# Layer-norm scales taken without 1/den, one-column operations in another form, and a new order of calls, in a four-block graph network kernel

## Chip, cores and metric

The kernel runs on the 8 cores of one Trainium2 chip. Each core has 8 of the 64 graphs and all the weights, and no core talks to another. The metric is the device time of the slowest core, in microseconds (us). The kernel before takes 416.99 us (median of 3 runs, 415.75 to 417.35).

## The reference

Four graph blocks follow each other on x (64 graphs x 128 nodes x 384). Each block's output is added to x and the sum is layer-normed. Cut to what matters here:

```python
def _layernorm(x, eps=1e-05): return (x - mean(x)) / sqrt(var(x) + eps)

# block 0 and 2: attention with 12 heads (2 also has an output projection)
# block 1, two layers s = 0, 1 (DIGCN):
a = softmax(h @ h.T / sqrt(D)); delta = a * adj
attn = delta / (sum(delta) + 1e-10)
ctx = (attn*upper) @ (h@wl) + diag(attn)*(h@ws) + (attn*lower) @ (h@wr)
h = relu((ctx - mean(ctx)) / sqrt(var(ctx) + 1e-12) * g + beta)
# block 3, two layers:
u = masked mix of h @ (h@W_left).T and h @ (h@W_right).T
d = exp(u) * adj; attention = d / (sum(d) + 1e-10)
ctx = attention @ (h @ W_lin)
h = relu((ctx - mean(ctx)) / (c*sqrt(var(ctx)) + 0.001) * a + b)     # c*c = D/(D-1)
# after each block
x = _layernorm(x + block(x))
```

## The kernel before

A core's 8 graphs are 4 pairs, and a pair is treated as two halves g = 0, 1 of 128 nodes. The number k names pair and block group: k = 0 to 3 are the four pairs in blocks 0 and 1, k = 4 to 7 the same pairs in blocks 2 and 3; s is the layer within block 1 or 3. So `context3(7, 1, 1)` is the last pair, last layer, second half. Matrices are multiplied in three products of high and low parts (`split_matmul`, L103 to L105).

There is one program for each engine. Each is a list of calls written out one by one, and the order of that list is the order on the engine; nothing is scheduled at run time. Engines meet through semaphores: each call waits at its head for what it reads, and a call that waits holds up everything behind it in its list. An engine also waits for its own results, through the helper `Chain`. On TensorE (PE) `transpose_x`, `project_q`, `project_k`, `project_v`, `head_scores` (L563), `transpose_probs` (L571), `heads_product` (L582) and `turn_heads` (L591) are the attention; `transpose_h` (L630), `left_right`, `scores3`, `linear3`, `transpose_delta3` (L717) and `context3` (L725) are block 3.

The layer norm of a context never divides the context by its denominator den: the unscaled context is normed, and its scale is corrected. Before, that correction is made with inv = 1/den: VectorE (DVE) makes den, inv (L1868, L1978) and inv squared (L1873, L1983), then the variance times inv squared (`ln_var`, L1919, L1996). In block 1 GpSimd (POOL) takes ln_var to the power -0.5 (L2808) and multiplies it by inv (L2811). In block 3 POOL takes the square root (`sigma`, L2849), and DVE makes sigma_eps (L2004), its reciprocal (L2007), the product with inv (`ln_scale`, L2009) and the shift (L2014).

The norm after each block is DVE `add_residual` (L1814), `y_stats` (L1819), `y_aggregate` (L1826), then POOL `y_norm`: y_vareps (L2781), y_rstd (L2785), y_scaled_mean (L2788), y_shift (L2791); then ScalarE (ACT) `normalise` (L1229). The last half is finished by DVE (`finish`, L1833). In the last pair's block 3 `centre_last` (L2030) and `scale_shift_last` (L2039) replace ACT's and POOL's work on the context. POOL also has `linear_bias3` (L2832), `apply_gain` (L2820) and `apply_shift` (L2825).

At the start, the weights Wq arrive in three chunks; ACT's `split_first_high` (L1156) and DVE's `split_first_low` (L1687) split each, and `x_high` (L1173) and `x_low` (L1707) split the turned x. The bias rows of block 0 arrive later and free `scale_biases` (L1700), behind which ACT's first `q_out` (L1185) stands.

Of the kernel before, what the change touches and what calls it, by code (L numbers as in the profile page):

```python
# [9 lines left out]
ALU = mybir.AluOpType  # L10
# [4 lines left out]
P = 128  # L15
# [11 lines left out]
DIGCN_EPS = 1e-12  # L27
SIGMA_EPS = 0.001
# [80 lines left out]
class Core:  # L109


    def __init__(self, nc, ctx):
# [22 lines left out]
        self.minus_one = sb("minus_one", [P, 1])  # L135
# [9 lines left out]
        self.y_scaled_mean = sb("y_scaled_mean", [P, 2])  # L145
# [46 lines left out]
        self.inv = sb("inv", [P, 2, 2])  # L192
        self.inv_squared = sb("inv_squared", [P, 2, 2])
# [5 lines left out]
        self.sigma_inv = sb("sigma_inv", [P, 2, 2])  # L199
# [69 lines left out]
        self.inv_ready = both("inv_ready")  # L269
# [227 lines left out]
def tensor_program(pe, core):  # L497
# [310 lines left out]
    heads_product(1, 1)  # L808
    similarity(0, 0, 1)
    turn_heads(1, 1)  # L810
    project_v(3, 0)
    linear(0, 0, 0, 2)
    transpose_probs(2, 0, 2)
    transpose_probs(2, 1, 0)
    transpose_delta(0, 0, 0)
    linear(0, 0, 1, 0)
    transpose_probs(2, 1, 1)
    transpose_h(1, 0, 0)
    context(0, 0, 0)
# [3 lines left out]
    linear(0, 0, 1, 2)  # L823
    similarity(1, 0, 0)
    turn_heads(2, 0)
    context(0, 0, 1)
    project_q(3, 2)
    linear(1, 0, 0, 0)
    linear(1, 0, 0, 1)
    transpose_h(1, 0, 1)  # L830
# [15 lines left out]
    linear(0, 1, 0, 0)  # L846
    turn_heads(2, 1)
    transpose_h(2, 0, 0)
    linear(0, 1, 0, 1)
    similarity(2, 0, 0)  # L850
    linear(1, 0, 1, 2)
    transpose_delta(1, 0, 1)
    linear(2, 0, 0, 0)
    similarity(0, 1, 0)
    context(1, 0, 1)
    linear(2, 0, 0, 1)
    similarity(0, 1, 1)
# [2224 lines left out]
```

## Time and profile before

| what | value |
|---|---|
| median of 3 runs | 416.99 us (415.75 to 417.35) |
| the profiled execution | 416.66 us, of which the slowest core's span 414.9 us |
| slowest core and the others | core 0: 414.9 us; cores 1 to 7: 410.8 to 411.9 us |
| PE, weight load | 391.9 us busy (94%), 360.2 us (87%) |
| DVE, ACT, POOL | 310.5 us (75%), 234.7 us (57%), 185.6 us (45%) |

An engine is busy while a compute instruction of it runs. The span is from the first to the last instruction of a core; the 1.76 us by which the execution is longer lie around it. [...] "Idle before" in a row is how long the engine had nothing before that instruction, and the name behind the arrow is what ended it.

### The profile page before, as it was taken

What the parts mean: (1) busy time and instruction counts of PE and PEld (TensorE: products, weight loads), DVE (VectorE), ACT (ScalarE), POOL (GpSimd) and SP (SyncE); (2) the same over time, 40 slices, a digit from 0 to 9 for tenths busy, and PEclk for the clock granted to TensorE, in tenths of its full rate; (3) what the DMA queues carried; (4) which work ended last, traced back from release to release, by engine and by line L of the source; (5) the groups of instructions that cost most, each with busy time, mean ns of one, the idle gap of its engine ahead of it and who ended that gap; (6) DMA issues with size and microseconds to landing.
All of it is one profiled execution on the core that took longest, in us unless ns stands there. A gap on an engine that the chain in (4) does not pass through costs nothing.

```text
span 414.9 us, 9601 instructions; the slowest of 8 cores (410.8 to 414.9 us)
## 1 busy us (share of the span) xinstructions
PE 391.9 (94%) x3218; PEld 360.2 (87%) x3218; DVE 310.5 (75%) x1173; ACT 234.7 (57%) x729; POOL 185.6 (45%) x311
## 2 busy tenths in 40 slices
PE   5899999999999999999999999999999999999870
PEld 4789899989998998999998989998999999999750
DVE  2262778568888987978998988778766764689886
ACT  3358698739724633322638888749784453353542
POOL 2122330535434475457736440140615371763986
PEclk8789999999999999999999999999999999999996
DMA  6996032100310000211010530010100000000112
GB/s 152 242 127 180 2 99 83 57 2 3 114 58 2 2 0 0 62 54 58 1 59 2 129 103 2 2 57 3 58 2 2 13 2 2 13 2 1 40 39 77
DMA packets 15216, 19.75 MB, mean 48 GB/s; under 512 B 1344, under 2 KB 15168, under 8 KB 15168
## 3 DMA queue, kind: packets, MB, share of 16 engines
q1 hardware_dynamic: 15168, 19.14, 17.1%
q8 instruction: 26, 0.43, 0.4%
q14 instruction: 22, 0.18, 0.1%
HBM read 17.57 MB, written 1.57 MB: 46 GB/s over the span
## 4 chain that ended last, share of the span: by engine, by line
PE 84%; DVE 3%; POOL 3%; DMA 3%; issue 2%; ACT 2%; SPq 1%; DVEq 0%; ACTq 0%; POOLq 0%
PE psum L103 20%; PE psum L105 18%; PE psum L104 18%; PE psum L571 5%; PE psum L668 5%; PE psum L563 3%; DMA v_bias<-in_L_gnn_bv_dram 3%; PE psum L582 3%; PE psum L638 3%; PE psum L630 2%; PE psum L725 2%; PE psum L591 1%; PE psum L515 1%; PE psum L600 1%; POOL y_rstd L2785 1%
## 5 line engine op out<-in xcount | busy, mean ns | idle before, releaser
L1198 ACT ACTIVATE probs<-scores,neg_max 128x128 f32<-128x128 f32 x192 | 74.4, 397 | 10.5 <-DVE neg_max L1743 10.5
L103 PE MATMUL psum<-high,hT_low 128*128 128x384 f32 x192 | 69.3, 361 | 0.0
L105 PE MATMUL psum<-high,hT_high 128*128 128x384 f32 x192 | 64.6, 336 | 0.0
L104 PE MATMUL psum<-low,hT_high 128*128 128x384 f32 x192 | 64.5, 336 | 0.0
L1743 DVE CUSTOM_DVE_ANT_0 scores<-psum,edge_bias 128x128 f32<-128x128 f32 x192 | 42.5, 285 | 10.3 <-issue 5.7
L103 PE MATMUL psum<-xT_high,low 128*128 128x256 f32 x144 | 44.4, 308 | 3.2 <-DVE low L1687 2.8
L104 PE MATMUL psum<-xT_low,high 128*128 128x256 f32 x144 | 41.7, 289 | 0.0
L2820 POOL TENSOR_TENSOR z<-z,gain 128x384 f32<-128x384 f32 x28 | 29.3, 1050 | 27.7 <-DVE z L1924 16.0
L105 PE MATMUL psum<-xT_high,high 128*128 128x256 f32 x144 | 41.6, 289 | 0.0
L103 PE MATMUL psum<-hT_high,low 128*128 128x256 f32 x144 | 41.5, 288 | 0.1
L104 PE MATMUL psum<-hT_low,high 128*128 128x256 f32 x144 | 40.1, 279 | 0.0
L105 PE MATMUL psum<-hT_high,high 128*128 128x256 f32 x144 | 40.1, 279 | 0.0
L103 PEld LDWEIGHTS psum<-high,hT_low 128*128 128x128 f32 x192 | 36.1, 188 | 2.5 <-issue 0.8
L1198 ACT ACTIVATION_READ_ACCUMULATOR probs<-scores,neg_max 128x1 f32 x192 | 37.6, 196 | 0.0
L104 PEld LDWEIGHTS psum<-low,hT_high 128*128 128x128 f32 x192 | 36.2, 189 | 0.9
L105 PEld LDWEIGHTS psum<-high,hT_high 128*128 128x128 f32 x192 | 36.1, 188 | 0.0
L103 PEld LDWEIGHTS psum<-xT_high,low 128*128 128x128 f32 x144 | 28.4, 197 | 4.9 <-DVE xT_low L1707 3.5
L1895 DVE TENSOR_TENSOR linear<-psum,bias 128x384 f32<-128x384 f32 x48 | 25.7, 548 | 6.9 <-PE psum L105 5.8
L1229 ACT ACTIVATE x<-y,y_shift,y_rstd 128x384 f32<-128x384 f32 x30 | 21.1, 704 | 16.1 <-POOL y_shift L2791 16.1
L2825 POOL TENSOR_TENSOR z<-z,shift 128x384 f32<-128x384 f32 x28 | 29.4, 1052 | 1.3
L104 PEld LDWEIGHTS psum<-xT_low,high 128*128 128x128 f32 x144 | 28.5, 198 | 0.3
L105 PEld LDWEIGHTS psum<-xT_high,high 128*128 128x128 f32 x144 | 28.3, 197 | 0.0
(162 smaller groups left out, 1113.3 us busy)
## 6 DMA issues: line engine op xcount, KB each, us to landing
out_dram<-x SPq DMA_DIRECT2D x8, 192.0 KB, 1.9
x<-in_x_dram SPq DMA_DIRECT2D x1, 1152.0 KB, 18.2
raw<-in_L_gnn_WlT_dram SPq DMA_DIRECT2D x2, 576.0 KB, 6.5
raw<-in_L_gnn_WsT_dram SPq DMA_DIRECT2D x2, 576.0 KB, 6.2
raw<-in_L_gnn_WrT_dram SPq DMA_DIRECT2D x2, 576.0 KB, 4.5
raw<-in_L_gnn_W_leftT_dram SPq DMA_DIRECT2D x2, 576.0 KB, 5.4
raw<-in_L_gnn_W_rightT_dram SPq DMA_DIRECT2D x2, 576.0 KB, 3.9
raw<-in_L_gnn_W_linT_dram SPq DMA_DIRECT2D x2, 576.0 KB, 6.1
```

The source lines that it names most:

```text
L103: pe.matmul(out, sl, mh, start=(i == 0), stop=False)
L104: pe.matmul(out, sh, ml, start=False, stop=False)
L105: last = pe.matmul(out, sh, mh, start=False, stop=(i == n - 1))
L563: mm = pe.matmul(ps[:, i, c * P:(c + 1) * P], core.qT[rows, c, tok], core.kT[rows, c, tok], start=True, stop=True)
L571: mm = pe.transpose(ps[:, b, i * P:(i + 1) * P], core.probs[:, g, 4 * b + i, :], ident[:, :])
L668: mm = pe.matmul(ps[:, bank, 0:D], core.delta_T[:, s, part, :], core.linear[:, s, r, :], start=(part == 0), stop=(part == 1))
L1198: ins = act.activation(core.probs[:, g, pos, :], core.scores[:, g, pos, :], ACT.Exp, scale=-1.0, bias=core.neg_max[:, g, pos:pos + 1], acc ...
L1229: act.activation(core.x[:, j % (2 * PAIRS), :], y_place(core, j), ACT.Identity, scale=core.y_rstd[:, g:g + 1], bias=core.y_shift[:, g:g + ...
L1743: dve.tensor_tensor_reduce(out=core.scores[:, g, pos, :], in0=ps[:, i, c * P:(c + 1) * P], in1=core.edge_bias[:, g, :], op0=ALU.add, op1=A ...
L1895: dve.tensor_tensor(core.linear[:, s, r, :], ps[:, bank_linear(k, s, g, r), 0:D], core.bias[:, s, r, :], ALU.add).then_inc(core.l1_lin_rea ...
L2820: chain.done(pool.tensor_tensor(core.z[:, s, g, :], core.z[:, s, g, :], core.gain[:, s, :], ALU.mult), ("gain", k, s, g))
L2825: pool.tensor_tensor(core.z[:, s, g, :], core.z[:, s, g, :], core.shift[:, s, :], ALU.add).then_inc(core.z_ready[s], 1)
```

## The change

The scales are taken in another way. In block 1 the variance gets den_eps = 1e-12 * den^2 added before the power -0.5 (which is the same scale, since den is not divided out first). In block 3 the denominator of the scale is c*sqrt(var) + 0.001*den, and its reciprocal is the scale. Neither 1/den nor its square is made. The shift of the norm after each block is one `tensor_scalar` with two factors in place of two `tensor_tensor`. The lists of calls on PE, DVE, ACT and POOL are in a new order, from the first microseconds to the last; PE's calls are the same 410. The core of the diff:

```diff
@@ def denominator(k, s, g)   (block 1, DVE)
-        chain.done(dve.reciprocal(core.inv[:, s, one], core.den[:, s, one]), ("inv", k, s, g))
-    def inverse_squared(k, s, g):
-        one = slice(g, g + 1)
-        chain.wait(("inv", k, s, g))
-        dve.tensor_tensor(core.inv_squared[:, s, one], core.inv[:, s, one], core.inv[:, s, one], ALU.mult).then_inc(
-            core.inv_ready[s], 1)
+        dve.tensor_scalar(core.den_eps[:, s, one], core.den[:, s, one], core.den[:, s, one], DIGCN_EPS, ALU.mult,
+                          ALU.mult).then_inc(core.den_ready[s], 1)
@@ def z_variance(k, s, g)
-        chain.done(dve.bn_aggr(out=core.ln_mv[:, s, g, :], in_=core.ln_stats[:, s, g, :]), ("ln_mv", k, s, g))
-        chain.wait(("ln_mv", k, s, g))
-        dve.tensor_scalar(core.ln_var[:, s, g:g + 1], core.ln_mv[:, s, g, 1:2], core.inv_squared[:, s, g:g + 1],
-                          DIGCN_EPS, ALU.mult, ALU.add).then_inc(core.var_ready[s], 1)
+        dve.bn_aggr(out=core.ln_mv[:, s, g, :], in_=core.ln_stats[:, s, g, :]).then_inc(core.var_ready[s], 1)
@@ def denominator3(k, s, g)   (block 3, DVE)
-        chain.done(dve.tensor_scalar(core.den[:, s, one], core.delta_sum[:, s, one], SUM_EPS, None, ALU.add), ("den", k, s, g))
-        chain.wait(("den", k, s, g))
-        chain.done(dve.reciprocal(core.inv[:, s, one], core.den[:, s, one]), ("inv", k, s, g))
-    def inverse_squared3(k, s, g):
...
+        chain.done(dve.tensor_scalar(core.den_eps[:, s, one], core.delta_sum[:, s, one], SUM_EPS, SIGMA_EPS, ALU.add,
+                                     ALU.mult), ("den", k, s, g))
@@ def context_variance(k, s, g)
-        chain.wait(("inv2", k, s, g))
-        chain.wait(("ln_mv", k, s, g))
-        dve.tensor_scalar(core.ln_var[:, s, g:g + 1], core.ln_mv[:, s, g, 1:2], core.inv_squared[:, s, g:g + 1], None,
-                          ALU.mult).then_inc(core.var_ready[s], 1)
+        dve.bn_aggr(out=core.ln_mv[:, s, g, :], in_=core.ln_stats[:, s, g, :]).then_inc(core.var_ready[s], 1)
@@ def norm_scale3(k, s, g)
-        chain.done(dve.tensor_scalar(core.sigma_eps[:, s, one], core.ln_pow[:, s, one], UNBIASED, SIGMA_EPS, ALU.mult,
-                                     ALU.add), ("sigma_eps", k, s, g))
+        chain.done(dve.tensor_scalar(core.sigma_eps[:, s, one], core.ln_pow[:, s, one], UNBIASED, core.den_eps[:, s, one],
+                                     ALU.mult, ALU.add), ("sigma_eps", k, s, g))
...
-        chain.done(dve.tensor_tensor(core.ln_scale[:, s, one], core.sigma_inv[:, s, one], core.inv[:, s, one], ALU.mult),
+        chain.done(dve.reciprocal(core.ln_scale[:, s, one], core.sigma_eps[:, s, one]), ("ln_scale", k, s, g))
@@ def y_norm(j)   (POOL)
-            chain.done(pool.tensor_tensor(core.y_scaled_mean[:, one], core.y_meanvar[:, g, 0:1], core.y_rstd[:, one],
-                                          ALU.mult), ("scaled_mean", j))
-            chain.wait(("scaled_mean", j))
-            pool.tensor_tensor(core.y_shift[:, one], core.y_scaled_mean[:, one], core.minus_one[:, 0:1],
+            pool.tensor_scalar(core.y_shift[:, one], core.y_meanvar[:, g, 0:1], core.y_rstd[:, one], -1.0, ALU.mult,
                                ALU.mult).then_inc(core.y_rstd_ready, 1)
@@ tensor_program, around the first pair's heads
     transpose_probs(0, 1, 1)
+    heads_product(0, 0)
     transpose_probs(0, 1, 2)
-    heads_product(0, 0)
+    project_q(1, 2)
+    turn_heads(0, 0)
     project_v(1, 0)
-    turn_heads(0, 0)
+    heads_product(0, 1)
     project_v(1, 1)
+    turn_heads(0, 1)
+    transpose_x(2, 0)
     transpose_x(2, 1)
-    heads_product(0, 1)
-    turn_heads(0, 1)
-    project_k(2, 0)
     transpose_h(0, 0, 0)
@@ tensor_program, the last two pairs
     context3(7, 0, 0)
     context3(7, 0, 1)
-    left_right(6, 1, 1)
-    left_right(6, 1, 2)
-    transpose_delta3(5, 1, 0)
-    linear3(6, 1, 0)
-    transpose_delta3(5, 1, 1)
     context3(5, 1, 0)
     scores3(6, 1, 0)
+    linear3(6, 1, 0)
+    scores3(6, 1, 1)
     linear3(6, 1, 1)
-    scores3(6, 1, 1)
     transpose_h(7, 1, 0)
     transpose_h(7, 1, 1)
+    context3(5, 1, 1)
     transpose_delta3(6, 1, 0)
-    context3(5, 1, 1)
+    transpose_delta3(6, 1, 1)
     left_right(7, 1, 0)
     left_right(7, 1, 1)
     left_right(7, 1, 2)
     context3(6, 1, 0)
-    transpose_delta3(6, 1, 1)
+    linear3(7, 1, 0)
     scores3(7, 1, 0)
     context3(6, 1, 1)
     scores3(7, 1, 1)
-    linear3(7, 1, 0)
     linear3(7, 1, 1)
     transpose_delta3(7, 1, 0)
+    context3(7, 1, 0)
     transpose_delta3(7, 1, 1)
-    context3(7, 1, 0)
     context3(7, 1, 1)
```

Three places where the order matters. The first is ACT at the very start, where Wq's three chunks (`high<-raw`) and the two halves of x (`xT_high`) are split. Before:

```order
L1156 ACT_TABLE_LOAD
L1156 ACTIVATE high<-raw 128x384 [waits first_loaded_0]
L1156 ACTIVATE high<-raw 128x384 [waits first_loaded_1]
L1173 ACTIVATE xT_high<-psum 128x3x128 [waits xT_done]
L1156 ACTIVATE high<-raw 128x384 [waits first_loaded_2]
L1173 ACTIVATE xT_high<-psum 128x3x128 [waits xT_done]
L1164 ACTIVATE high<-raw 128x1152 [waits raw_loaded_1]
```

and in the changed kernel:

```order
L1152 ACT_TABLE_LOAD
L1152 ACTIVATE high<-raw 128x384 [waits first_loaded_0]
L1169 ACTIVATE xT_high<-psum 128x3x128 [waits xT_done] x2
L1152 ACTIVATE high<-raw 128x384 [waits first_loaded_1]
L1152 ACTIVATE high<-raw 128x384 [waits first_loaded_2]
```

Both halves of x are split before ACT waits for Wq's second chunk.

The second is DVE at the very end, from the statistics of the last context to the scale of its half; here `heads_out` holds the last two halves' sums. Before:

```order
L1989 BN_STATS ln_stats<-psum 128x6
L2030 SCALAR_TENSOR_TENSOR z<-psum,ln_mv,gain 128x384
L1993 BN_AGGR ln_mv<-ln_stats 128x2
L1996 TENSOR_SCALAR ln_var<-ln_mv,inv_squared 128x1
L1814 SCALAR_TENSOR_TENSOR y<-z,x 128x384
L2004 TENSOR_SCALAR sigma_eps<-ln_pow 128x1
L2007 RECIPROCAL sigma_inv<-sigma_eps 128x1
L2009 TENSOR_TENSOR ln_scale<-sigma_inv,inv 128x1
L1819 BN_STATS y_stats<-y 128x6
L2039 SCALAR_TENSOR_TENSOR z<-z,ln_scale,shift 128x384
```

and in the changed kernel, beginning one statistics earlier:

```order
L1970 BN_STATS ln_stats<-psum 128x6
L1974 BN_AGGR ln_mv<-ln_stats 128x2
L2002 SCALAR_TENSOR_TENSOR z<-psum,ln_mv,gain 128x384
L1964 TENSOR_SCALAR den_eps<-delta_sum 128x1 x2
L1970 BN_STATS ln_stats<-psum 128x6
L1974 BN_AGGR ln_mv<-ln_stats 128x2
L1982 TENSOR_SCALAR sigma_eps<-ln_pow,den_eps 128x1
L1985 RECIPROCAL ln_scale<-sigma_eps 128x1
L1810 SCALAR_TENSOR_TENSOR y<-z,x 128x384
L2011 SCALAR_TENSOR_TENSOR z<-z,ln_scale,shift 128x384
L1815 BN_STATS y_stats<-y 128x6
```

The 128x384 centring of the first half now stands ahead of the last context's statistics, and two one-column operations are gone between these and the end of the scale.

The third is POOL at the end: the last bias, the gain and shift of pair 6, the two square roots of pair 7 and the first of four `y_norm`. Before:

```order
L2832 TENSOR_TENSOR linear<-linear,bias 128x384 x2
L2820 TENSOR_TENSOR z<-z,gain 128x384
L2825 TENSOR_TENSOR z<-z,shift 128x384
L2849 TENSOR_TENSOR ln_pow<-ln_var,half_pos 128x1 x2
L2781 TENSOR_TENSOR y_vareps<-y_meanvar,ln_eps 128x1
L2785 TENSOR_TENSOR y_rstd<-y_vareps,half_neg 128x1
L2788 TENSOR_TENSOR y_scaled_mean<-y_meanvar,y_rstd 128x1
L2791 TENSOR_TENSOR y_shift<-y_scaled_mean,minus_one 128x1
```

and in the changed kernel:

```order
L2766 TENSOR_TENSOR linear<-linear,bias 128x384 x2
L2754 TENSOR_TENSOR z<-z,gain 128x384
L2783 TENSOR_TENSOR ln_pow<-ln_mv,half_pos 128x1
L2759 TENSOR_TENSOR z<-z,shift 128x384
L2783 TENSOR_TENSOR ln_pow<-ln_mv,half_pos 128x1
L2720 TENSOR_TENSOR y_vareps<-y_meanvar,ln_eps 128x1
L2723 TENSOR_TENSOR y_rstd<-y_vareps,half_neg 128x1
L2727 TENSOR_SCALAR y_shift<-y_meanvar,y_rstd 128x1
```

One square root moved ahead of the shift, and each `y_norm` has three instructions in place of four.

## Rows read from the trace of the kernel before

**Rows 1.** The cores: span and mean granted clock.
```profile
core 0: 414.9 us, clock 0.979
core 1: 411.8 us, clock 0.982
...
core 3: 411.1 us, clock 0.990
```

**Rows 2.** Busy time by stretch, core 0: PE, weight load, DVE, ACT, POOL, clock.
```profile
10.00:20.00 10.00, 8.64 (x54) 8.43 (x52) 2.54 (x5) 2.88 (x4) 0.47 (x1) 0.75 0.86 239
20.00:30.00 10.00, 8.83 (x82) 7.74 (x83) 6.70 (x35) 5.00 (x23) 2.88 (x3) 0.83 0.99 133
30.00:380.00 350.00, 348.22 (x2929) 322.22 (x2928) 271.05 (x1030) 209.56 (x669) 153.00 (x242) 1.00 0.13 37
380.00:400.00 20.00, 18.75 (x130) 16.41 (x128) 17.23 (x65) 9.48 (x21) 16.26 (x29) 1.00 0.09 31
400.00:415.00 15.00, 2.19 (x6) 0.73 (x5) 10.66 (x37) 4.21 (x8) 10.69 (x21) 0.75 0.18 66
```

**Rows 3.** What PE waited for, core 0: total, times, longest.
```profile
PE psum L103 <- DVE low L1687: 2.8, 1, 2.8
PE psum L103 <- ACT qT L1185: 2.0, 1, 2.0
...
PE psum L591 <- ACT oT L1214: 0.6, 1, 0.6
PE psum L725 <- POOL linear L2832: 0.6, 2, 0.3
PE psum L103 <- ACT delta_T L1296: 0.5, 1, 0.5
```

**Rows 4.** The start on core 0, DVE's timeline.
```profile
8.35 0.56 DVE L1707 TENSOR_TENSOR xT_low<-psum,xT_high 128x384 fp32r<-128x384 f32 x1 [0.56 <-ACT xT_high L1173]
8.82 1.49 DVE L1687 TENSOR_TENSOR low<-raw,high 128x384 fp32r<-128x384 f32 x3
...
19.12 0.15 DVE L1700 TENSOR_SCALAR minus_beta<-beta 128x1 f32<-128x1 f32 x1 [6.56 <-DMA v_bias<-in_L_gnn_bv_dram]
```

**Rows 5.** The bias rows on core 3, DVE's timeline.
```profile
14.94 0.15 DVE L1700 TENSOR_SCALAR minus_beta<-beta 128x1 f32<-128x1 f32 x1 [2.28 <-DMA v_bias<-in_L_gnn_bv_dram]
```

**Rows 6.** One-column groups by shape, whole span, core 0.
```profile
L1983 DVE TENSOR_TENSOR inv_squared<-inv 128x1 f32<-128x1 f32 x16 | 3.7, 230 | 0.1
L1996 DVE TENSOR_SCALAR ln_var<-ln_mv,inv_squared 128x1 f32<-128x1 f32 x16 | 3.4, 214 | 1.7
L2009 DVE TENSOR_TENSOR ln_scale<-sigma_inv,inv 128x1 f32<-128x1 f32 x16 | 3.4, 210 | 0.5
L1978 DVE RECIPROCAL inv<-den 128x1 f32<-128x1 f32 x16 | 2.6, 164 | 0.5
```

**Rows 7.** POOL tiles: `y_scaled_mean`, `y_shift`, and the one TENSOR_SCALAR; min/median/max.
```profile
L2788 POOL TENSOR_TENSOR y_scaled_mean<-y_meanvar,y_rstd x31: 189/190/571, 44.4 to 410.8; 128x1 f32<-128x1 f32 x31
L2756 POOL TENSOR_SCALAR edge_tmp<-adj x4: 1070/1073/2155, 21.2 to 74.3; 128x256 f32<-128x256 f32 x4
```

**Rows 8.** The end on core 0, DVE's timeline.
```profile
403.49 0.57 DVE L1989 BATCH_NORM_STATS2 ln_stats<-psum 128x6 f32<-128x384 f32 x1
403.97 0.60 DVE L2030 SCALAR_TENSOR_TENSOR z<-psum,ln_mv,gain 128x384 f32<-128x384 f32 x1
404.49 0.17 DVE L1993 BATCH_NORM_AGGREGATE ln_mv<-ln_stats 128x2 f32<-128x6 f32 x1
404.77 0.21 DVE L1996 TENSOR_SCALAR ln_var<-ln_mv,inv_squared 128x1 f32<-128x1 f32 x1
404.90 0.55 DVE L1814 SCALAR_TENSOR_TENSOR y<-z,x 128x384 f32<-128x384 f32 x1
...
410.98 0.18 DVE L1826 BATCH_NORM_AGGREGATE y_meanvar<-y_stats 128x2 f32<-128x6 f32 x1
412.14 0.48 DVE L1833 TENSOR_SCALAR x<-heads_out,y_meanvar,y_rstd 128x384 f32<-128x384 f32 x1 [0.98 <-POOL y_rstd L2794]
```

**Rows 9.** PE's timeline late on core 0: contexts of pair 7, layer 0, and turning its result.
```profile
371.26 1.46 PE L725 MATMUL psum<-linear,delta_T 128*128 128x384 f32 x4
...
383.19 0.82 PE L630 MATMUL psum<-ident,h 128*128 128x128 f32 x6
```

**Rows 10.** The chain that ended last, around the last products on core 0.
```profile
394.00 0.12 PE psum L104
...
394.94 0.65 PE psum L725 x2
...
397.04 0.18 PE psum L104
```

More of the change, by code:

```diff
@@ L808, in tensor_program @@
     heads_product(1, 1)
+    project_v(3, 0)
+    transpose_delta(0, 0, 0)
+    turn_heads(1, 1)
     similarity(0, 0, 1)
-    turn_heads(1, 1)
-    project_v(3, 0)
+    transpose_probs(2, 0, 2)
+    transpose_h(1, 0, 0)
     linear(0, 0, 0, 2)
-    transpose_probs(2, 0, 2)
+    linear(0, 0, 1, 0)
+    context(0, 0, 0)
     transpose_probs(2, 1, 0)
-    transpose_delta(0, 0, 0)
-    linear(0, 0, 1, 0)
     transpose_probs(2, 1, 1)
-    transpose_h(1, 0, 0)
-    context(0, 0, 0)
     linear(0, 0, 1, 1)
@@ L823, in tensor_program @@
     linear(0, 0, 1, 2)
+    turn_heads(2, 0)
     similarity(1, 0, 0)
-    turn_heads(2, 0)
+    linear(1, 0, 0, 0)
     context(0, 0, 1)
     project_q(3, 2)
-    linear(1, 0, 0, 0)
+    transpose_h(1, 0, 1)
     linear(1, 0, 0, 1)
-    transpose_h(1, 0, 1)
     linear(1, 0, 0, 2)
@@ L1052, in tensor_program @@
     transpose_out(6, 1)
+    heads_product(7, 0)
+    transpose_h(4, 1, 0)
+    transpose_h(4, 1, 1)
     transpose_probs(7, 1, 0)
-    heads_product(7, 0)
+    turn_heads(7, 0)
+    transpose_probs(7, 1, 1)
+    transpose_probs(7, 1, 2)
     transpose_delta3(5, 0, 0)
-    linear3(5, 0, 1)
-    transpose_probs(7, 1, 1)
-    turn_heads(7, 0)
-    transpose_probs(7, 1, 2)
     project_out(6, 1)
     transpose_out(7, 0)
-    transpose_h(4, 1, 0)
-    transpose_h(4, 1, 1)
+    linear3(5, 0, 1)
+    transpose_h(6, 0, 0)
     heads_product(7, 1)
-    transpose_h(6, 0, 0)
     project_out(7, 0)
     turn_heads(7, 1)
+    transpose_h(6, 0, 1)
+    left_right(4, 1, 0)
     transpose_delta3(5, 0, 1)
-    left_right(4, 1, 0)
-    context3(5, 0, 0)
     transpose_out(7, 1)
@@ L1073, in tensor_program @@
     left_right(4, 1, 2)
+    project_out(7, 1)
+    context3(5, 0, 0)
     context3(5, 0, 1)
-    transpose_h(6, 0, 1)
-    project_out(7, 1)
     scores3(4, 1, 0)
@@ L1356, in scalar_program @@
     exponential(0, 0, 0)
-    normalise(1)
+    exponentials(1, 1, 0)
     q_out(2, 0)
     q_out(2, 1)
+    q_out(2, 2)
     probs_out(1, 0, 0)
@@ L1500, in scalar_program @@
     q_out(6, 1)
-    normalise(15)
+    exponentials(5, 1, 0)
     probs_out(5, 0, 0)
@@ L2807, in norm_scale @@
         pool.wait_ge(core.var_ready[s], 2 * k + g + 1)
-        chain.done(pool.tensor_tensor(core.ln_pow[:, s, one], core.ln_var[:, s, one], core.half_neg[:, 0:1], ALU.pow),
-                   ("ln_pow", k, s, g))
-        chain.wait(("ln_pow", k, s, g))
-        pool.tensor_tensor(core.ln_scale[:, s, one], core.ln_pow[:, s, one], core.inv[:, s, one], ALU.mult).then_inc(
-            core.scale_ready[s], 1)
+        chain.done(pool.tensor_tensor(core.ln_var[:, s, one], core.ln_mv[:, s, g, 1:2], core.den_eps[:, s, one], ALU.add),
+                   ("ln_var", k, s, g))
+        chain.wait(("ln_var", k, s, g))
+        pool.tensor_tensor(core.ln_scale[:, s, one], core.ln_var[:, s, one], core.half_neg[:, 0:1], ALU.pow).then_inc(core.scale_ready[s], 1)
     def apply_gain(k, s, g):
@@ L3015, in gpsimd_program @@
     sigma(6, 1, 1)
+    y_norm(27)
     linear_bias3(7, 1, 0)
```

1281 lines of the change are left out of this document (618 added, 663 removed).

## The prediction

> **What bounds the kernel now.** I read the cores first, then the busy time by stretch, then what TensorE (PE) waited for, and last the start and the end on core 0.
>
> The cores: core 0 takes 414.9 us, the others about 3 us less [rows 1]. The metric is the slowest core, so the forecast is made for core 0, and the reader is to see why it is late. Its bias rows of block 0 land at 19.12 us [rows 4], where core 3 has them at 14.94 [rows 5]. [...]
>
> The stretches: from 30 to 380 us PE is busy 348.22 of 350 us [rows 2]. All that the other engines do there is hidden, and no more than 1.8 us can be won there by anything that leaves PE's calls alone. From 380 to 400 PE idles 1.25 us; after 400 it works 2.19 us and the rest is DVE, POOL and ACT. What can be won lies at the start, in that 1.8, in the 1.25, and in the last 12 us.
>
> **The change part by part.**
>
> *DVE's one-column operations.* Block 3 loses four for each of 16 halves (reciprocal 164 ns, square 230, ln_var 214, product with inv 210 [rows 6]): 0.82 us, or 13.1 us in all. Block 1 exchanges three for one, so some 5.8 us with the same prices. That is 19 us of DVE's 310, and before 380 us it is worth nothing: PE covers it. Were that cover gone, it would be worth at most what DVE holds up, and that is within the 1.8 us. `ln_shift` and `y_shift` change form only.
>
> *POOL's y_norm.* Each of 31 loses `y_scaled_mean`, 0.19 us as a rule, 0.57 at worst [rows 7], and gets a TENSOR_SCALAR as shift in place of a TENSOR_TENSOR. No one-column TENSOR_SCALAR of POOL is in the trace. The lower bound is 0.19 us, what the smallest POOL operations take; the upper is the 256-column one, 1.07 [rows 7]. I take 0.2: most of the 1.07 must be columns, since a one-column operation of another kind takes 0.19. Before 400 us this too is covered.
>
> The 0.57 deserves a word: it is three times the median for the same work, so something held POOL up. [...]
>
> *The end.* From the statistics at 403.49 to the last aggregate's end at 411.16 DVE has no idle time in the trace, 7.67 us, and then POOL's y_vareps and y_rstd and the last 0.48 us follow, unchanged [rows 8]. In the new order this stretch loses the centring (0.52 us from its start to the next), `ln_var` with the wait ahead of it (404.49 to 404.90, less the aggregate's 0.12: about 0.3) and two products with inv (0.2 each): 1.2 us. It gains none. But the centring now stands ahead of the last statistics, with two den_eps (0.3), while `ln_var` of the first half, a reciprocal and two products leave that part: +0.8 against -0.8. The last statistics also wait for `context3(7, 1, 1)`; its transposed delta is now copied by ACT behind `normalise3(6, 1, 1)` and `normalise(27)`, which can delay it by half a us. I take its start as unchanged relative to the end of PE's big products, with a bound of 0.5 later. So -1.2, bounds -0.6 and -1.8.
>
> *PE from 384 to 396.* `transpose_delta3(6, 1, 1)` moves ahead of `left_right(7, 1, 0)`, and `linear3(7, 1, 0)` ahead of `scores3(7, 1, 0)`. Two waits should go: 0.5 for ACT's delta_T and 0.3 for POOL's linear [rows 3]. Against that the result of layer 0 of pair 7 is wanted sooner. Between its contexts and its turning PE had 11.9 us [rows 9]. Now there are two contexts, two `scores3` and two `linear3` between: 2 x 0.65 + 18 x 0.12 + 18 x 0.175 = 6.6 us [rows 10]. What must happen meanwhile on DVE is two statistics (0.57), two aggregates (0.17), two centrings (0.60) and a scale and shift (taken as 0.60 too) [rows 8], with about eight small ones at 0.2 [rows 6]: 4.9, and ACT's relu, for which I take 0.6: 5.5 us, if no engine is late elsewhere. It fits by one microsecond. What follows, splitting the turned result before `left_right(7, 1, 0)`, has no better cover than before, so I charge 0.4. Since the end hangs on DVE and POOL as much as on PE, I pass on only half of the rest: -0.2, bounds -1.0 and +1.5.
>
> *PE at 44 us.* `turn_heads(0, 1)` waited 0.6 us for ACT's oT [rows 3]; `project_v(1, 1)` now lies between. But `transpose_h(0, 0, 0)` follows sooner, and needs `normalise(0)`, now behind a weight split on ACT. Half of it: -0.3, bounds -0.6 and +0.5.
>
> *The rest of 30 to 380.* Some chains are closer on PE, some wider. 1.8 us less the 0.6 already counted can be won, and each chain that no longer fits adds its lack. I take 0, bounds -1.0 and +2.0.
>
> *The start.* ACT and DVE split x before Wq's second chunk, so `x_low` is not behind it on ACT and the first projection, which waited 2.8 us [rows 3], can begin sooner: now the second `x_low` starts at 8.35 after 0.56 us of waiting for ACT, and the first weight part behind it ends near 9.3 [rows 4]; without that wait, and with that part done earlier, both are ready near 8.4, 0.9 us sooner. On cores 1 to 7 this is a gain. On core 0 it is not: PE would reach the wait for the bias rows sooner and wait 2.9 us in place of 2.0. Zero, bounds -0.9 and +1.7 (below).
>
> Sum: -1.2 - 0.2 - 0.3 + 0 + 0 = -1.7 us. The profiled execution took 416.66 us, 0.33 less than the median shown, so it would take 414.96, and the median 415.3 us.
>
> **The rivals.** 0.5% of the time, 2.1 us, is about what a measurement of this kernel can tell from no change.
>
> *As forecast*, the end shortened and the middle hidden: 413.9 to 416.5, chance 0.40.
>
> *More is won.* If the bias rows are on time in the runs timed, the start's 0.9 us counts, and if the waits in the middle go too (1.0): 415.3 - 1.9 = 413.4. For it speaks that seven of eight cores had the rows in time; against it, that the slowest core decides and was 3 us behind. If the second slow stretch of clock on core 0 goes as well, up to 3 us come with it, 412.5 at the least that I'd name. Chance 0.25.
>
> *The change does not do what it says for the time.* The end is bound by another chain (POOL's bias, gain, shift and square roots up to its `y_norm`), which has lost only one-column work, and DVE then idles where it was busy: 417.0 less 0.3 to 0.6, 416.5 to 417.5. Chance 0.14.
>
> *Slower: TensorE waits where the new order has drawn the chains together*, above all for layer 0 of pair 7. The place is `transpose_h(7, 1, 0)`. It decides as soon as the 5.5 us above take over 6.6 + 1.7 + 2.1 = 10.4 us, since 1.7 us of gain and 2.1 us of tolerance must be eaten first. One chain alone would hardly do it; the same shortage at the weights or attention chains of the middle would, and each us lost there is a us of the whole, since nothing in 350 us is slack. Price 3 to 5 us: 418.5 to 420.5. Chance 0.16.
>
> *Slower by the clock.* On core 0 PE idles 0.9 us longer at 18 us. The clock fell after the shorter wait, for part of 20 to 30 us (0.83 [rows 2]), so 0.17 x 10 = 1.7 us of full-rate work was lost. If it falls for twice as long, +1.7, and the time is 417.0. [...] Chance 0.05.
>
> **How the numbers follow.** The likeliest case gives 415.3. The range: its own spread of 1.3 us on each side, opened downwards to most of the second case (412.9) and upwards over the third and fifth (417.7). Outside are about 0.08 below and 0.12 above. Faster by over 0.5% means below 414.9: 0.14 of the first case and 0.22 of the second, 0.36. Slower means above 419.1: 0.12 of the fourth, and 0.04 in all for several bounds of the others going wrong at once: 0.16. Within: 0.48.
>
> **What would show it.** In the profile of the changed kernel: DVE's busy time about 15 to 19 us lower; POOL's TENSOR_SCALAR `y_shift` near 0.2 us; PE's busy time unchanged, and 348 or more of 350 us in the middle; no wait of `turn_heads` at 44 us; from the last context's statistics to the end of the last aggregate 6.5 us in place of 7.67; `transpose_h(7, 1, 0)` without a wait; core 0 still the slowest, its first projection about 0.9 us earlier, and a longer wait for `q_out`. The forecast is wrong if PE waits over 1 us in the middle, if the slowest core is another, or if POOL and not DVE carries the end.

## The result, and the profile after

The changed kernel takes 414.47 us (median of 11 runs, 413.95 to 415.84) against 416.06 us for the kernel before in runs beside it: a ratio of 0.9964, 95% interval 0.9948 to 0.9979. That is 1.5 us less, inside the 0.5% taken as no change. The forecast was 415.3 us, 1.7 us less. It started from 416.99 us for the kernel before, a median of 3 runs; with 11 runs that median is 416.06. The number came out nearly right, and the experiments show that it did so because steps that missed cancelled each other: that part is luck. The profiled execution took 415.84 us. Some executions are slow, with a lower granted clock on some cores (in after_w64, one of the kernels below, 464.48 us with 0.81 on four cores, where the median is 413.25); ratios leave them out, while the medians are over all runs.

The page's first part, busy time and instructions of each engine:
```profile
PE 393.0 (95%) x3218; PEld 362.4 (88%) x3218; DVE 296.1 (71%) x1077; ACT 236.7 (57%) x729; POOL 179.0 (43%) x279
```
DVE has 96 instructions and 14.4 us less than the 310.5 us of before, POOL 32 instructions and 6.6 us less than 185.6.

The cores (span, clock), which answer to [rows 1]:
```profile
core 0: 414.1 us, clock 0.986
core 1: 412.9 us, clock 0.986
...
core 3: 411.8 us, clock 0.987
```
Core 0 is again the longest in this profile, but over the 11 runs the slowest core was core 0 three times, core 7 three times, 4 and 5 twice and 1 once. In 25 runs of the kernel before, taken with the first set of experiments, core 0 was slowest in 3. So [rows 1] showed one execution, no habit. Nor are core 0's bias rows always late: they landed at 19.12 us in [rows 4], and here the operation behind them starts at 15.38.
```profile
15.38 0.15 DVE L1696 TENSOR_SCALAR minus_beta<-beta 128x1 f32<-128x1 f32 x1 [2.64 <-DMA v_bias<-in_L_gnn_bv_dram]
```

Busy time by stretch on core 0, columns as in [rows 2]:
```profile
10.00:20.00 10.00, 9.70 (x57) 9.70 (x58) 4.74 (x9) 3.56 (x5) 3.38 (x3) 1.00 0.90 241
20.00:30.00 10.00, 9.08 (x102) 8.27 (x101) 6.19 (x46) 6.71 (x33) 0.00 (x0) 1.00 0.92 118
30.00:380.00 350.00, 346.77 (x2908) 321.48 (x2907) 256.95 (x934) 208.58 (x656) 148.75 (x219) 1.00 0.14 36
380.00:400.00 20.00, 19.10 (x129) 16.96 (x127) 17.30 (x61) 10.56 (x24) 14.78 (x25) 1.00 0.09 30
400.00:415.00 15.00, 2.64 (x5) 0.94 (x5) 8.93 (x27) 3.67 (x6) 9.75 (x17) 0.57 0.18 66
```
The granted clock, the share of TensorE's full speed, was 1.00 from 10 to 30 us, where [rows 2] have 0.75 and 0.83. In the middle, 30 to 380 us, PE is busy 1.45 us less than before and has 21 matmuls fewer (2908 against 2929). From 10 to 30 us it has 23 more, so by 380 us core 0 stands where it stood before, although it started faster.

What PE waited for on core 0, as [rows 3]:
```profile
PE psum L511 <- DMA x<-in_x_dram: 2.2, 1, 2.2
PE psum L103 <- DVE xT_low L1703: 1.6, 2, 1.2
PE psum L721 <- ACT delta_T L1292: 1.6, 2, 1.2
...
PE psum L567 <- issue: 0.9, 1, 0.9
PE psum L567 <- ACT probs L1194: 0.7, 1, 0.7
PE psum L626 <- ACT x L1225: 0.6, 1, 0.6
PE psum L587 <- ACT oT L1210: 0.6, 1, 0.6
```
(PE's and ACT's lines are 4 lower now.) The waits for `low` and for the bias rows' q_out are gone, and core 0 waits for its x instead. The wait of `turn_heads` has moved, from 44 us to `turn_heads(7, 1)` near 311 us. New ones stand at `transpose_h(3, 0, 1)`, 150 us, for ACT's normalise, and at `transpose_probs(4, 1, 2)`, 227 us. On core 0 `transpose_probs(0, 1, 1)`, at 34.6 us, has a gap of 0.9 us for which the profile names no cause. The last two contexts wait 1.6 us for the copies of delta_T. Before, PE idled 0.87 us at the same place, and the profile named nothing:
```profile
401.39 0.88 PE L725 MATMUL psum<-linear,delta_T 128*128 128x384 f32 x2 [0.87 <-issue]
```

The one-column operations, in place of those of [rows 6], by shape (mean ns behind the comma):
```profile
L1982 DVE TENSOR_SCALAR sigma_eps<-ln_pow,den_eps 128x1 f32<-128x1 f32 x16 | 3.3, 208 | 3.0 <-POOL ln_pow L2783 2.0 <-issue 0.7
L1864 DVE TENSOR_SCALAR den_eps<-den 128x1 f32<-128x1 f32 x16 | 3.3, 207 | 0.0
L1985 DVE RECIPROCAL ln_scale<-sigma_eps 128x1 f32<-128x1 f32 x16 | 2.6, 164 | 0.5
L1964 DVE TENSOR_SCALAR den_eps<-delta_sum 128x1 f32<-128x1 f32 x16 | 2.0, 143 | 0.0
```
A TENSOR_SCALAR whose scalar is a column of its own takes 207 ns, one with constants alone 143. A row 384 times as long takes three to four times as long: one column costs 143 to 208 ns, 384 columns some 560.

POOL's new `y_shift` (min/median/max, first and last start):
```profile
L2727 POOL TENSOR_SCALAR y_shift<-y_meanvar,y_rstd x31: 267/267/1410, 41.9 to 410.1; 128x1 f32<-128x1 f32 x31
```
Its median is 267 ns, its mean 400. The two operations that it replaces had medians of 190 and 189 ns and means of 216 and 286.

DVE's timeline at the end, which answers to [rows 8]:
```profile
403.93 0.56 DVE L1970 BATCH_NORM_STATS2 ln_stats<-psum 128x6 f32<-128x384 f32 x1 [0.56 <-PE psum L721]
404.53 0.18 DVE L1974 BATCH_NORM_AGGREGATE ln_mv<-ln_stats 128x2 f32<-128x6 f32 x1
...
409.03 0.56 DVE L1810 SCALAR_TENSOR_TENSOR heads_out<-z,x 128x384 f32<-128x384 f32 x1
409.62 0.56 DVE L1815 BATCH_NORM_STATS2 y_stats<-heads_out 128x6 f32<-128x384 f32 x1
410.22 0.18 DVE L1822 BATCH_NORM_AGGREGATE y_meanvar<-y_stats 128x2 f32<-128x6 f32 x1
411.34 0.48 DVE L1829 TENSOR_SCALAR x<-heads_out,y_meanvar,y_rstd 128x384 f32<-128x384 f32 x1 [0.94 <-POOL y_rstd L2723]
```
From 403.93 to 410.40 are 6.47 us, in place of 7.67. POOL's last two operations follow as before.

**Where the middle went.** One core hides it under its own start, so here are medians over the eight cores of when a call starts (us from the core's start; the kernels of the last four rows are explained below). The tail is from `context3(7, 1, 1)` to the end.

```
kernel                project_q  head_scores  left_right  context3     end    tail
                      (0, 0)     (2, 0)       (7, 1, 0)   (7, 1, 1)
before                 10.16      62.33        382.21      399.34     411.75  12.37
after                   9.48      61.82        383.73      400.41     411.74  11.35
before_packed          10.61      62.89        384.21      401.40     413.76  12.35
block3_only            10.20      62.16        381.08      397.96     409.78  11.70
old_order_padded       10.40      62.86        380.56      397.47     409.11  11.65
after_h64               9.51      61.24        381.11      398.03     409.64  11.26
```
The changed kernel is 0.5 us ahead at 62 us and 1.5 us behind at 382: 2.0 us are lost in the stretch that the forecast held to be neutral.

In the traces the same matmuls follow each other more slowly. `linear(1, 1, 0, 1)` and `linear(1, 1, 0, 2)` are 18 matmuls in a row in both kernels; first and last of them in PE's timeline on core 5, before:
```profile
144.09 0.42 PE L103 MATMUL psum<-high,hT_low 128*128 128x384 f32 x1
...
147.12 0.34 PE L105 MATMUL psum<-high,hT_high 128*128 128x384 f32 x1
```
and after:
```profile
144.93 0.42 PE L103 MATMUL psum<-high,hT_low 128*128 128x384 f32 x1
...
148.00 0.34 PE L105 MATMUL psum<-high,hT_high 128*128 128x384 f32 x1
```
3.03 us for 17 intervals, 178.2 ns each, have become 3.07, 180.6. The means of `linear`, `linear3` and `left_right` show it, while `project_q` and `project_k` mostly became a little shorter. Between these two kernels single calls also differ by their waits, since the order is another; the run before_packed, below, has the same order, and there 1 call of 384, 1 of 192 and 1 of 128 fails to be slower. The diff holds no reason but one: it takes small tiles out of a list of tiles, and the tiles behind them can start at another address. The weight tiles high and low stand ahead of all four in that list; xT and hT stand behind the first two (4 and 8 B a partition), mT behind the other two as well (16 B each). The traces hold no addresses. The places that the expectations on record name (0 or 64 modulo 128 B), and the 64 and 128 B by which they have the small tiles move the large ones, are the author's own count from that list, and no trace shows them; the runs show what padding of a known size does to the intervals.

The theory (layout): how far apart the two operands of a matmul start sets how fast the matmuls follow each other. Its rival (order): the neighbours in the new order, what other engines do meanwhile, set the interval.

### The profile page after: what moved, and what is told of

Its sections match the earlier page's. It is cut to its first block, busy times and chain, and to the rows that moved or that the text cites. A ratio compares the mean times of both kernels' runs of the same rounds, so it can differ in the third digit from the quotient of the medians.

```text
span 414.1 us, 9457 instructions; the slowest of 8 cores (411.5 to 414.1 us)
## 1 busy us (share of the span) xinstructions
PE 393.0 (95%) x3218; PEld 362.4 (88%) x3218; DVE 296.1 (71%) x1077; ACT 236.7 (57%) x729; POOL 179.0 (43%) x279
## 4 chain that ended last, share of the span: by engine, by line
PE 86%; DVE 5%; issue 3%; POOL 2%; ACT 2%; DMA 1%; SPq 0%; POOLq 0%; DVEq 0%; ACTq 0%
PE psum L103 21%; PE psum L105 20%; PE psum L104 20%; PE psum L567 5%; PE psum L664 4%; PE psum L559 3%; PE psum L578 3%; PE psum L634 3%; PE psum L626 3%; PE psum L721 2%; DMA x<-in_x_dram 1%; PE psum L511 1%; PE psum L587 1%; POOL y_rstd L2723 1%; DVE scores L1739 1%
## 5 line engine op out<-in xcount | busy, mean ns | idle before, releaser
L2720 POOL TENSOR_TENSOR y_vareps<-y_meanvar,ln_eps 128x1 f32<-128x1 f32 x32 | 6.7, 210 | 57.5 <-DVE y_meanvar L1822 57.2
L1202 ACT ACTIVATE probs<-psum 128x512 f32<-128x512 f32 x48 | 26.8, 594 | 5.1 <-PE psum L567 4.5
```

The source lines that it names most:

```text
L1202: act.activation(core.probs[:, g, 4 * b:4 * b + 4, :].rearrange("p h q -> p (h q)"), ps[:, b, :], ACT.Copy).then_inc(core.pT_ready, 1)
```

## The experiments

Twelve kernels, in three sets; those of a set ran on one chip with the same runs of the kernel before. The expectations on record give intervals such as 174.5 and 180.5 ns for `linear`: means over intervals below one and a half times the median, a cut that left out more of the long intervals of before than of after. The mean of whole calls, used from here on, has 184.1 and 186.2: the shift is 2 to 3 ns a matmul, not 6.

**Set 1: addresses, order and arithmetic taken apart.** after_padded puts unused tiles back:
```
+        self.pad_a = sb("pad_a", [P, 1])        # ahead of minus_two
+        self.pad_b = sb("pad_b", [P, 2])        # ahead of y_shift
+        self.pad_c = sb("pad_c", [P, 2, 2])     # ahead of ln_stats
+        self.pad_d = sb("pad_d", [P, 2, 2])     # ahead of ln_scale
```


> The changed kernel with four unused tiles of 4 to 16 B put where minus_one, y_scaled_mean, inv_squared and sigma_inv stood, so that every large tile has the start address that it has in the kernel before (xT_high 64 B, hT_high 64 B and mT_high 128 B higher than in the changed kernel). Layout theory: the mean start-to-start interval of the matmuls goes back from 180.5 to 174.5 ns in linear, from 118.6 to 115.7 in left_right, and up from 177.3 to 182.7 in project_v and from 177.5 to 181.5 in project_out; over their counts (397, 416, 112, 64) that is 2.4 + 1.2 - 0.6 - 0.3 = 2.7 us less on the TensorE path, with the small groups about 2.3, so 412.2 us, ratio to before 0.991. Rival, the order (what the other engines do beside each matmul) sets the intervals: they stay at 180.5 and 118.6, and the time stays at 414.5, ratio 0.996.

before_packed moves the same lines of the kernel before (minus_one, y_scaled_mean, inv_squared, sigma_inv) behind `u`, the last tile, and changes nothing else.

> The kernel before with minus_one, y_scaled_mean, inv_squared and sigma_inv allocated behind all other tiles instead of among them; nothing else differs, and every large tile then starts where it does in the changed kernel. Layout theory: linear 180.5 ns, left_right 118.6, project_v 177.3, and 418.3 us, ratio 1.0055. Rival, the order sets the intervals: linear 174.5, left_right 115.7, and 416.1 us, ratio 1.000.

new_arith_old_order is the changed kernel with the four call lists of before:

> The changed kernel's arithmetic and tiles, with the call lists of all four engines as before (the 32 calls of inverse_squared and inverse_squared3 left out). Layout theory: linear 180.5 ns, left_right 118.6 as in the changed kernel, for the addresses are its own; the end gains 1.1 us and the middle loses 2.3: about 417.0 us, ratio 1.002 to 1.005. Rival, the order sets the intervals: linear 174.5, left_right 115.7, the end gains 1.1, so 415.0 us, ratio 0.997. The shorter vector work alone, if it were worth more than my forecast says, would bring it below 414.5.

old_arith_new_order is the kernel before with the changed lists, and in DVE's
```
     denominator3(k, s, g)
+    inverse_squared3(k, s, g)
```


> The arithmetic and tiles of before in the order of the changed kernel; each inverse_squared stands right behind its denominator, and five denominators are moved ahead of their variance, which the old arithmetic needs. Layout theory: linear 174.5 ns, left_right 115.7, the start gains 0.4 to 0.9 on the cores with an early input, the end gains nothing: 415.2 us, ratio 0.996 to 1.000. Rival, the order sets the intervals: linear 180.5, left_right 118.6: 417.5 us, ratio 1.004.

Measured: after_padded 413.58 us, ratio 0.9947 (0.9927 to 0.9968); before_packed 417.09, 1.0039 (1.0020 to 1.0059); new_arith_old_order 413.79, 0.9963 (0.9939 to 0.9986); old_arith_new_order 430.97, 1.0370 (1.0342 to 1.0397).

before_packed settles the first question. Same instructions, same order, four tiles elsewhere: 1.6 us slower (0.8 to 2.5), and in the table above it is 0.56 us behind at 62 us and 2.0 at 382, so 1.4 us are lost between, in small steps from 100 us on. Core 5's timeline of the same 18 matmuls:
```profile
145.87 0.42 PE L103 MATMUL psum<-high,hT_low 128*128 128x384 f32 x1
...
148.95 0.34 PE L105 MATMUL psum<-high,hT_high 128*128 128x384 f32 x1
```
3.08 us, as after, not as before. The means over the calls (ns a matmul, median of the cores):

```
kernel               linear  left_right  linear3  project_q  project_v
before                184.1     119.0     179.1     123.3      188.1
before_packed         186.8     121.9     181.4     122.1      186.7
new_arith_old_order   186.8     121.9     181.4     122.1      186.6
old_order_padded      184.2     119.1     179.1     123.3      188.2
after                 186.2     121.7     183.0     123.7      183.9
after_padded          183.7     118.9     180.7     125.3      185.4
after_h64             183.7     118.9     180.7     124.0      184.0
after_w64             183.7     119.0     180.6     125.3      185.5
old_order_h64         184.3     119.4     178.9     122.1      187.0
```
The rows of old order fall into two kinds by the addresses alone, whatever the arithmetic, and so do those of the new order. So the rival does not explain this shift. The order does move some groups: at equal addresses linear3 takes 1.6 ns more in the new order and project_v 2.7 less. With the counts of the program (432 matmuls of linear, 432 of left_right, 144 of linear3) the 2.6 ns are 2.6 us; project_q and project_k (216 each) give back 1.2 to 1.3 ns, 0.5 us, and project_v (144) 0.2: about 1.9 us.

The second finding is a surprise: the new arithmetic in the old order, at the worse addresses, is as fast as the changed kernel by the ratios (0.9963 and 0.9964).

old_arith_new_order missed both theories' numbers by 13 us and more. Its intervals are near those of before (183.6, 118.9). What PE waited for, core 4:
```profile
PE psum L103 <- DVE mT_low L1936: 2.7, 3, 1.8
PE psum L103 <- DVE xT_low L1707: 2.5, 2, 2.1
PE psum L103 <- DVE hT_low L1930: 2.2, 2, 1.2
```
PE waits for DVE. The order fits the shorter vector work and not the longer; but I chose the places of the 32 `inverse_squared` and moved five denominators, so the 15 us are no price of the order.

**Set 2: which address, and the arithmetic by itself.** after_h64 adds
```
+        self.pad_h = sb("pad_h", [P, 16])       # 64 B, ahead of hT_high
+        self.pad_z = sb("pad_z", [P, 16])       # 64 B, ahead of z
```


> The changed kernel with 64 B of padding ahead of hT_high and 64 B ahead of z: hT_high and hT_low start at 64 modulo 128 B as in the kernel before, and everything ahead of them stays where the changed kernel has it (xT_high at 64 modulo 128, where before has 0). If hT's own start is what the groups that read it respond to: linear 175.5 ns, left_right 115.7, linear3 176, scores3 117.3, while project_q and project_k keep the 117.2 of the changed kernel instead of the 118.8 of before; 2.6 + 0.5 us less on TensorE than the padded one before it would be 0.5 us under it, about 413.0 us, ratio 0.993. If the distance between tiles or the place of mT matters more than hT's start, linear stays at 180.5.

old_order_h64 has the same two lines in new_arith_old_order:

> The changed arithmetic in the order of before, with the same 128 B of padding as the run ahead of it. The unpadded form of it took 413.8 us. Layout theory: linear and left_right drop by 5 and 3 ns, 2.6 us over their counts with linear3 and scores3: 411.3 us, ratio 0.990, the shortest of all kernels so far. Rival, the shorter intervals are given back in waits for the vector engine: 413 us or more, ratio above 0.994.

old_order_padded has the four tiles of after_padded in new_arith_old_order:

> The changed arithmetic in the order of before and with the tile addresses of before (the four unused tiles): the arithmetic alone. By the terms of my forecast (the end 1.2, y_norm 0.2, nothing in the middle) it is 1.2 to 1.4 us under before: 413.9, ratio 0.997. By the run in the same order at the changed addresses, which stood 1.5 us under before with intervals that cost some 2.3 us, it is nearly 4 us under before: 411.6, ratio 0.991.

after_w64 has 64 B of padding ahead of `high` and 64 B behind `low`: the weights move by 64 B, and xT, hT and mT by 128.

> The changed kernel with 64 B of padding ahead of the weight tiles high and low and 64 B behind them, ahead of ident: the weights start at 64 modulo 128 B instead of 0, and hT_high stays at 0, xT_high at 64. If the distance between the two operands modulo 128 B sets the interval: linear drops to 175, left_right to 115.7 (hT 0, weights 64), and project_q and project_k rise to 118.8 (both 64); 412.7 us. If the absolute start of hT does: linear stays at 180.5, left_right at 118.6, project_q at 117.2, and 414.5 us.

Measured: after_h64 413.51 us, ratio 0.9938 (0.9907 to 0.9968); old_order_h64 411.29, 0.9904 (0.9869 to 0.9939); old_order_padded 411.36, 0.9889 (0.9853 to 0.9925); after_w64 413.25, 0.9942 (0.9916 to 0.9968).

after_w64 tells distance from place. after_h64 moves hT by 64 B and leaves the weights, after_w64 moves hT by 128 and the weights by 64. Both put 64 B more between the two, and in both linear and left_right are short again: 183.7 ns where the changed kernel has 186.2, and 118.9 and 119.0 where it has 121.7. On core 5 the 18 matmuls of after_w64
```profile
145.06 0.42 PE L103 MATMUL psum<-high,hT_low 128*128 128x384 f32 x1
...
148.10 0.34 PE L105 MATMUL psum<-high,hT_high 128*128 128x384 f32 x1
```
take 3.04 us. after_w64 puts 64 B more between the operands of project_q too, the weights and xT, and it went from 123.7 to 125.3; after_h64 leaves them alone, and it has 124.0. So it is the distance between the two operands. `scores3`, whose operands are hT and mT, fits too: its median interval is 118 ns in after_h64, which puts 64 B more between them, and 120 in after_w64, which moves both by 128 B, and in the changed kernel. The small tiles act on the intervals as the 64 B do: after_padded has 183.7 and 118.9 as well, 125.3 in project_q and 118 in scores3. The page shows it too, in the mean duration of a group (after first):
```profile
L103 PE MATMUL psum<-high,hT_low 128*128 128x384 f32 x192 | 69.7, 363 | 0.0
...
L103 PE MATMUL psum<-hT_high,low 128*128 128x256 f32 x144 | 41.7, 290 | 0.4 <-DVE hT_low L1918 0.4
```
and after_w64:
```profile
L103 PE MATMUL psum<-high,hT_low 128*128 128x384 f32 x192 | 69.4, 362 | 0.0
...
L103 PE MATMUL psum<-hT_high,low 128*128 128x256 f32 x144 | 41.4, 287 | 0.4 <-DVE hT_low L1920 0.4
```
The only padding of a known size that came between two operands was 64 B, and no run shows what in the chip causes the effect.

old_order_padded is the arithmetic alone: 0.9889, or 4.6 us less (3.1 to 6.1), where my terms gave 1.2 to 1.4. old_order_h64, where project_q has 122.1 ns in place of 123.3, is equal to it within the intervals. These two are the fastest kernels of the study.

Order against order at equal addresses: 0.9947 beside 0.9889, and 0.9938 beside 0.9904. The second pair shared a chip; the medians behind its ratios are 412.8 and 411.3, so the new order is 1.5 us slower, but the two intervals overlap. At the changed kernel's own addresses the ratios are equal, 0.9964 and 0.9963, with intervals that leave room for 1 us. The eight cores' median spans in the profiled executions differ by 0.8 us in the second pair (409.64 and 408.84) and by 1.15 at the changed kernel's addresses (411.74 and 410.59). So the new order seems to cost about 1 us, and the runs do not settle its size.

**Set 3: parts of the arithmetic, and half of the order.** y_norm_only:
```
-            chain.done(pool.tensor_tensor(core.y_scaled_mean[:, one], core.y_meanvar[:, g, 0:1], core.y_rstd[:, one],
-                                          ALU.mult), ("scaled_mean", j))
...
+            pool.tensor_scalar(core.y_shift[:, one], core.y_meanvar[:, g, 0:1], core.y_rstd[:, one], -1.0, ALU.mult,
```


> The kernel before, its order and tile addresses, with the new y_norm alone (y_scaled_mean left out, y_shift by a TENSOR_SCALAR). The whole arithmetic in this order and at these addresses won 4.2 us. My forecast gives y_norm 0.2 us for the TENSOR_SCALAR at the end: 415.2 us, ratio 0.9995. If a shorter y_norm also ends waits of ACT's normalise in the middle: up to 1 us, ratio 0.998. If the TENSOR_SCALAR is as long as the 1.07 us one: 415.6 or more, ratio above 1.000.

block3_only takes denominator3, context_variance, norm_scale3, centre_last and sigma from the changed kernel:

> The kernel before, its order and tile addresses, with block 3's new layer norm alone (the 16 calls of inverse_squared3 left out, den_eps kept in the tile inv). My forecast's terms: the end less what lies in the order, -0.8 to -1.2 us, and nothing in the middle: 414.2 us, ratio 0.997 to 0.998. From the two traces in the same order, in which the calls of 295 to 400 us came 1.4 us earlier and the tail was 1.1 shorter: -2.5 us, 412.8, ratio 0.994.

block1_only takes denominator, z_variance and norm_scale:

> The kernel before, its order and tile addresses, with block 1's new layer norm alone (the 16 calls of inverse_squared left out, den*den*eps kept in the tile inv). My forecast: no time, for TensorE covers it: ratio 1.000. From the two traces in the same order: the calls between 34 and 295 us came 1.0 us earlier in all, of which y_norm has a part: -0.7 us, ratio 0.998.

new_then_old joins the lists:

> The changed arithmetic at the tile addresses of before, in the changed order up to transpose_x(7, 1) on TensorE (about 277 us; the other engines up to x_high(7, 0), x_low(7, 1) and bias_x(5, 1)) and in the order of before from there on. The old order throughout took 411.4 us, the new one throughout 413.3 to 413.6. If the changed order loses its 2 us in the last third, where I foresaw the waits of pair 7: 411.4 us, ratio 0.990. If it loses them in the first two thirds (waits seen at 150 and 227 us): 413.4, ratio 0.995. Half each: 412.4, ratio 0.9925.

Measured: y_norm_only 415.54 us, ratio 0.9996 (0.9964 to 1.0027); block3_only 413.03, 0.9941 (0.9919 to 0.9963); block1_only 415.77, 1.0008 (0.9990 to 1.0026); new_then_old 412.63, 0.9940 (0.9920 to 0.9961).

Only block 3's layer norm shows a gain beyond its interval: 2.4 us. For the other two the intervals still allow 1.5 us (y_norm) and 0.4 (block 1). Against before, in the same order, its calls come 1.13 us earlier by `left_right(7, 1, 0)` and 1.38 by the last context, nearly all of it after 295 us, and the tail is 0.67 us shorter. Busy time on core 4 from 300 to 380 us, before, block3_only and old_order_padded:
```profile
300.00:380.00 80.00, 79.43 (x620) 74.77 (x618) 56.41 (x185) 36.53 (x85) 37.98 (x56) 1.00 0.02 5
```
```profile
300.00:380.00 80.00, 79.67 (x623) 75.38 (x622) 50.34 (x148) 37.39 (x86) 38.87 (x58) 1.00 0.02 5
```
```profile
300.00:380.00 80.00, 79.92 (x621) 75.39 (x613) 49.84 (x149) 37.81 (x86) 39.62 (x55) 1.00 0.02 5
```
DVE has 6 us less to do there, but PE is busy only 0.24 and 0.49 us more. Nor do PE's waits add up to less. From 300 to 400 us on core 4, before has
```profile
PE psum L725 <- issue: 1.2, 2, 0.9
PE psum L103 <- ACT delta_T L1296: 0.5, 1, 0.5
```
and three smaller ones, 2.5 us in all. In block3_only these two are gone, and others, 2.9 us in all, stand in their place:
```profile
PE psum L717 <- DVE delta L1964: 1.2, 2, 0.8
PE psum L725 <- POOL linear L2800: 0.6, 1, 0.6
PE psum L103 <- DVE mT_low L1936: 0.6, 1, 0.6
PE psum L103 <- DVE hT_low L1930: 0.5, 1, 0.5
```
So the edit shows that block 3's arithmetic brings the calls forward. That it does so through DVE's shorter work is likely, but which wait it ends is not shown. The three parts give 0.9945 multiplied, the whole gave 0.9889 (0.9853 to 0.9925) on another chip, with 6 runs. The intervals overlap, and whether the parts win more together than apart stays open.

By the ratios new_then_old stands with after_padded (0.9940 and 0.9947) and not with old_order_padded (0.9889), though its interval and the last one's just overlap and all three ran on different chips. That speaks for a loss in the first two thirds of the new order, ahead of 277 us, where the waits at 150 and 227 us are, rather than at pair 7. How much of it lies there is open, and a cost of the seam between the two lists can't be told from it.

## Why the prediction came out as it did

*The bound.* That PE bounds the middle is right. That no more than 1.8 us could be won there did not hold: the new arithmetic in the old order takes 2.2 us out of the stretch from 62 to 382 us (old_order_padded, median core). And the bound missed that "busy" hides the rate. PE's calls were left alone in number, not in where their operands stand. That is the step that failed most: "I take 0, bounds -1.0 and +2.0" for the rest of 30 to 380 us, which measured +2.0 by the median core, the very bound. The table of calls shows in its place, from 62 to 382 us: the addresses cost 1.4 us (before_packed), the arithmetic wins 2.2, and the new order loses 2.2 (after_h64 against old_order_padded). That makes 1.4 of the 2.0; the rest is open.

*DVE's one-column operations.* 19 us less was forecast, busy time fell by 14.4. Two forms were held to change nothing: sigma_eps, now with a column as its second scalar, takes 208 ns in place of 150, 0.9 us over 16, and `ln_shift` 214 in place of 160, 0.65 over 12. Summed one by one, DVE's instructions on core 0 take 17.5 us less, which is close to the forecast less these two (19 and 1.55). The remaining 3.1 us are overlap: DVE's instructions start before the one ahead has ended (403.97 and 404.49 in [rows 8]), and busy time counts such a stretch once. "Before 380 us it is worth nothing" holds for block 1 (1.0008) and fails for block 3: 1.1 us won by `left_right(7, 1, 0)` in the old order.

*y_norm.* 0.2 us for the TENSOR_SCALAR, inside the bounds 0.19 and 1.07; it measured 0.267, and 0.40 as a mean, so a `y_norm` is shorter by 0.1 us and not by 0.19. The sum took no gain from it, and alone it shows none (0.9996). One `y_shift` took 1410 ns where the median is 267; before, the longest took 1313. What held POOL up in these, and in the `y_scaled_mean` of 0.57 us in [rows 7], no run here shows.

*The end.* -1.2 us forecast; -1.20 in the timeline on core 0 and -1.02 from the last context to the end over the cores. Right, and its two parts are now apart: 0.67 is block 3's arithmetic, 0.4 the order (11.65 to 11.26). The half microsecond by which ACT's copy could delay the last context did come: PE idles 1.6 us ahead of the last two contexts, where it idled 0.87. DVE carries the end, as was said: the chain that ended last has it from 403.93 us to the last aggregate at 410.22. In the kernel before that chain ran over POOL, from 401.46 to 408.96, so the two engines were close there.

*PE from 384 to 396.* `transpose_h(7, 1, 0)` has no wait, as worked out, and the 0.4 charged for splitting its result is there, 0.44 us ahead of `left_right(7, 1, 0)`. The wait of 0.5 for delta_T and POOL's two are gone. From `left_right(7, 1, 0)` to `context3(7, 1, 1)` are 16.7 us instead of 17.1: -0.4, of which -0.2 was forecast.

*PE at 44 us.* The wait of `turn_heads` is gone there and one of 0.6 us stands at 311 us, and the gap of 0.9 us at 34.6 us is new. On core 0 the 0.3 us are not to be seen.

*The start.* Zero was taken because core 0 was thought to be the slowest core always. The first projection came 0.7 us sooner over the cores; 0.5 of it is left at 62 us. The premise is wrong: the cores take turns, and core 0's bias rows were early this time, so this counts. On core 0 the clock did not fall: it was 1.00 from 10 to 30 us.

*The rivals.* "More is won" expected a faster start and waits in the middle to go. Both gains are real in size: calls start 0.5 us sooner at 62 us, and the middle can be 2.2 us shorter. But the second comes from the arithmetic, which the forecast held to be worth nothing there, and it is whole only in the old order (411.4 us). "Slower by waits in the new order" is real too, at about 1 us and not 3 to 5, and rather in waits such as those at 150, 227 and 311 us than at `transpose_h(7, 1, 0)`. "The change does not do what it says" and "slower by the clock" did not come: the end shortened by 1.2 us, and the clock stayed up. The likeliest case had none of this in the middle, and no case had the addresses; gains and losses nearly cancelled.

## What to carry to other kernels

When a diff adds or removes tiles, however small, list where the operands of the busiest matmuls start, before and after: a neutral-looking edit moved 1.6 us in 416. A busy share near 100% doesn't say that the work runs at its best rate; compare start-to-start intervals of the same calls. And take the arithmetic and the order of such a change apart before keeping both: here the arithmetic in the old order, with hT's addresses kept, takes 0.9904 of the time of before and the full change 0.9964, a difference of 2.5 us, measured on two chips.

## What was not expected of the hardware

In fp32 products of 128 x 128 by 256 or 384 columns, 119 to 187 ns apart, 64 B more between the starts of the stationary and the moving operand changed how soon the matmuls follow each other. Against the changed kernel they came 2.5 ns sooner in linear (186.2 to 183.7) and 2.7 to 2.8 in left_right (121.7 to 119.0 and 118.9), in after_h64 and in after_w64, and 1.6 ns later in project_q (123.7 to 125.3, after_w64). It was turned on and off by moving either operand. That is 1 to 2% of an interval. No other distance was tried with padding of a known size.
